# Weight preparation of an attention and ternary-weight FFN layer, put at other positions of the schedule (Trainium2, 8 cores)

### What is the reference?

```python
xn = layernorm(x)                                  # x: (8, 4096, 1024), no affine part
x  = x + attention(xn) + ffn(xn)

def attention(x):                                  # 8 heads of 256, latent rank 64
    q = x @ Wq.T
    kv_latent = x @ Wkv_down.T
    k, v = kv_latent @ Wk_up.T, kv_latent @ Wv_up.T
    return merge(softmax(q k^T * 256**-0.5) v) @ Wo.T   # every token sees all 4096

def weight_quant(w):                               # 4096 x 1024 weights
    scale = 1 / clip(mean(abs(w)), 1e-5)           # ONE mean over the whole matrix
    return clip(round(w * scale), -1, 1) / scale

def act_quant(x):                                  # one scale per token
    scale = 127 / clip(max(abs(x), axis=-1), 1e-5)
    return clip(round(x * scale), -128, 127) / scale

def bitlinear(x, w): return act_quant(x) @ weight_quant(w).T
def ffn(x):
    return bitlinear(silu(bitlinear(x, w_gate)) * bitlinear(x, w_up), w_down)
```

### Which lines change?

Only the positions of steps change; no step is added, removed or resized. Positions of the steps, before and after:

| step | before | after |
|---|---|---|
| sums of the gate weights | 156 to 272 | 72 to 171 |
| sums of the up weights | 277 to 503 | 178 to 356 |
| sums of the down weights | 508 to 734 | 364 to 542 |
| means (gate, up, down) | 277, 508, 740 | 180, 366, 552 |
| rounding of the gate slabs | 283 to 502 | 186 to 358 |
| rounding of the up slabs | 516 to 735 | 372 to 544 |
| rounding of the down weights | 746 to 832 | 558 to 697 |

The loads of the output weights stay at positions 94 to 143. The query products also stay: every fourth position up to 191.

```diff
--- before.py
+++ after.py
@@ -145,24 +145,24 @@
 MISC_G += [(Q_AT[i], ("q",) + Q_JOBS[i]) for i in range(30)]
 MISC_G += [(160 + 2 * i, ("mc", i)) for i in range(8)]
 MISC_G += [(64 * (n + 1) + 3, ("bias", n)) for n in range(NW)]
-MEAN_G = (277, 508, 740)
+MEAN_G = (180, 366, 552)
 MISC_G += [(MEAN_G[s], ("mean", s)) for s in range(3)]
 MISC = by_position(MISC_G)
 
 
 def abs_at(j):
     if j < 32:
-        return 156 + (15 * j) // 4
-    return 277 + (73 * (j - 32)) // 10 if j < 64 else 508 + (73 * (j - 64)) // 10
-
-
-SLAB_G = [283 + (146 * s) // 10 if s < 16 else 516 + (146 * (s - 16)) // 10 for s in range(32)]
+        return 72 + (32 * j) // 10
+    return 178 + (575 * (j - 32)) // 100 if j < 64 else 364 + (575 * (j - 64)) // 100
+
+
+SLAB_G = [186 + (115 * s) // 10 if s < 16 else 372 + (115 * (s - 16)) // 10 for s in range(32)]
 
 SLABS = [(s, half, c) for s in range(2) for half in range(2) for c in range(8)]
 
 
 def wd_tern_at(i):
-    return 746 + (28 * i) // 10
+    return 558 + (45 * i) // 10
 
 
 
@@ -172,10 +172,10 @@
 ABS_LOAD = by_position((FIRST if j < 3 else max(FIRST, abs_at(j - 3) + 1), j) for j in range(96))
 WD_ROUND = by_position((wd_tern_at(i), i) for i in range(32))
 WD_OUT = by_position((wd_tern_at(i) + 3, i) for i in range(32))
-WD_LOAD = by_position((742 + 2 * i if i < 3 else wd_tern_at(i - 3) + 4, i) for i in range(32))
+WD_LOAD = by_position((552 + 2 * i if i < 3 else wd_tern_at(i - 3) + 4, i) for i in range(32))
 TERN = by_position((SLAB_G[i] + 3 * (1 - k), (i, k)) for i in range(32) for k in (1, 0))
 TERN_OUT = by_position((SLAB_G[i] + 4, i) for i in range(32))
-SLAB_LOAD = by_position((200 + i if i < 2 else SLAB_G[i - 2] + 8, i) for i in range(32))
+SLAB_LOAD = by_position((168 + i if i < 2 else SLAB_G[i - 2] + 8, i) for i in range(32))
 WO_LOAD = by_position((94 + 7 * i, i) for i in range(8))
 Q_LOAD = by_position((64 * n - 46, n) for n in range(3, NW))
 Q_STORE = by_position((Q_AT[i] + 3, i) for i in range(30))
```

### Where does the old version spend its time?

One profiled execution on the slowest core, in us unless ns is written; L12 is line 12 of the kernel. 1 busy time (PEld: TensorE's weight loads), 2 busy tenths in 40 slices (PEclk: granted clock), 3 DMA queues, 4 the chain that ended last, 5 costly groups with the idle time before them and its releaser, 6 DMA issues.

```text
span 2847.9 us, 54496 instructions; the slowest of 8 cores (2819.2 to 2847.9 us)
## 1 busy us (share of the span) xinstructions
PE 2506.8 (88%) x15822; PEld 1070.3 (38%) x15942; DVE 2065.4 (73%) x2864; ACT 1670.9 (59%) x2453; POOL 941.6 (33%) x1313
## 2 busy tenths in 40 slices
PE   4698888988838999999999889999998999999998
PEld 2233222222213444444444444444444444444443
DVE  6755899888547777777777777777777777777753
ACT  4366888788725556555555555555555565555531
POOL 6211067666762223222222222222222222222220
PEclk9699999899969999999999999999999999999999
DMA  9444777666558777887777677777786777787732
GB/s 234 104 74 109 206 185 211 189 192 182 149 140 133 137 138 132 142 144 151 149 142 139 131 132 144 139 146 151 140 151 130 141 140 138 146 151 151 136 80 71
DMA packets 933950, 412.67 MB, mean 145 GB/s; under 512 B 887680, under 2 KB 888832, under 8 KB 929568
## 3 DMA queue, kind: packets, MB, share of 16 engines
q1 hardware_dynamic: 901168, 306.53, 56.4%
q0 software_dynamic: 32496, 102.64, 13.2%
HBM read 180.52 MB, written 24.82 MB: 72 GB/s over the span
## 4 chain that ended last, share of the span: by engine, by line
PE 48%; DVE 19%; issue 16%; ACT 8%; DMA 4%; POOL 4%; DVEq 1%; ACTq 0%; SPq 0%; POOLq 0%; another core or an unknown queue 0%
PE psF L799 12%; PE psF L764 8%; PE psF L775 8%; DVE smf L957 7%; PE psF L863 4%; PE psF L823 4%; DVE smf L899 3%; PE psF L849 3%; PE psF L836 3%; ACT stg L1199 2%; PE psF L687 2%; PE psF L662 2%; ACT ptb L1172 2%; DVE stg L1011 2%; ACT stg L1205 2%
## 5 line engine op out<-in xcount | busy, mean ns | idle before, releaser
L1172 ACT ACTIVATE ptb<-psF,smf 128x1024 bf16<-128x1024 f32 x640 | 710.5, 1112 | 755.3 <-DVE smf L957 750.6
L957 DVE TENSOR_REDUCE smf<-psF 128x1 f32<-128x1024 f32 x640 | 778.9, 1218 | 174.4 <-PE psF L863 172.8
L775 PE MATMUL psF<-w,xr 128*128 128x512 fp8e4 x2048 | 532.5, 382 | 25.4 <-DVE stg L1000 24.9
L899 DVE TENSOR_REDUCE smf<-psF 128x2 f32<-128x1024 f32 x384 | 457.4, 1219 | 122.0 <-PE psF L687 117.7
L799 PE MATMUL psF<-w,stg 128*128 128x512 fp8e4 x1984 | 505.5, 390 | 33.1 <-DVE stg L1000 32.8
L764 PE MATMUL psF<-w,xr 128*128 128x512 fp8e4 x2048 | 533.2, 382 | 0.0
L1223 ACT ACTIVATE ptb<-psF 128x512 bf16<-128x512 f32 x768 | 418.1, 606 | 131.7 <-PE psF L823 122.1
L1377 POOL TENSOR_TENSOR osb<-osb,smf 128x260 f32<-128x260 f32 x160 | 98.9, 618 | 728.8 <-ACT osb L1186 725.5
L1000 DVE SCALAR_TENSOR_TENSOR stg<-stg,psF 128x512 f32<-128x512 f32 x256 | 175.3, 685 | 220.4 <-ACT stg L1199 219.4
L823 PE MATMUL psF<-tb,lat_b 65*128 65x512 bf16 (+1 forms) x747 | 294.6, 398 | 44.6 <-ACT ptb L1223 42.4
L863 PE MATMUL psF<-lat_b,qd_b 64*128 64x512 bf16 x1280 | 253.4, 391 | 61.8 <-ACT ptb L1172 53.0
(11 more groups left out here) (109 smaller groups left out, 2183.1 us busy)
## 6 DMA issues: line engine op xcount, KB each, us to landing
stg<-WdT SPq DMA_DIRECT2D x64, 512.0 KB, 4.8
xr<-x POOLq DMA_DIRECT2D x33, 512.0 KB, 4.6
stg<-x SPq DMA_DIRECT2D x32, 512.0 KB, 7.1
stg<-WgT SPq DMA_DIRECT2D x32, 512.0 KB, 5.2
stg<-WgT POOLq DMA_DIRECT2D x16, 1024.0 KB, 7.8
stg<-WuT SPq DMA_DIRECT2D x32, 512.0 KB, 5.3
stg<-WuT POOLq DMA_DIRECT2D x16, 1024.0 KB, 6.9
stg<-x POOLq DMA_DIRECT2D x31, 512.0 KB, 6.2
```

Source lines behind the costliest of these rows:

```text
L775: m = pe.matmul(fbank(up_use(u)), xqT[tc % 2][:, dc * 128:(dc + 1) * 128], wu8[:, dc * NI + isl * 512: dc * NI + (isl + 1) * 512], start=( ...
L899: ve.tensor_reduce(mx[n % 2].rearrange("pp (x c) -> pp c x", c=8)[:, c, j * 2: j * 2 + 2], bank(slot_bank["s1", k1], 2).rearrange("pp (h k ...
L957: ve.tensor_reduce(negu[:, v % 32:v % 32 + 1], bank(slot_bank["unit", v], 2), axis=AX.X, op=ALU.max, negate=True).then_inc(*v_unit.up(v))
L1172: ac.activation(pr[r % 3][:, o:o + 1024], bank(slot_bank["unit", v], 2), AF.Exp, bias=negu[:, v % 32:v % 32 + 1]).then_inc(*a_unit.up(v))
```

### What were the times without the change?

| | before |
|---|---|
| median of 3 runs | 2862.06 us (2852.98 to 2927.17) |
| profiled execution, own time | 2849.48 us |
| its span, slowest core (core 4) | 2847.9 us |
| spans of the eight cores | 2819.2 to 2847.9 us |
| PE busy | 2506.8 us (88%) |
| DVE busy | 2065.4 us (73%) |
| ACT busy | 1670.9 us (59%) |
| POOL busy | 941.6 us (33%) |
| DMA | 412.67 MB, mean 145 GB/s |

### What happened to the run time?

The kernel now needs 0.92% less time.

The kernel after takes 2831.43 us (median of 4 runs, 2831.01 to 2833.29), against 2860.78 us before (4 runs). The ratio is 0.9908, with a 95% interval of 0.9887 to 0.9929: about 26 us, or 0.9%, faster. The medians differ by 29 us, because the one of before includes a slow run (2927.17 us) that the ratio leaves out. The profiled execution after took 2831.01 us, its cores 2802.7 to 2829.4 us. The profiled execution of before, 2849.48 us, was quicker than all four timed runs of that kernel, so the two traces differ by only 18 us on the mean of the cores.

A forecast was written before the change was run, and what follows sets the result against it. VectorE was taken to bound the attention by heads from 350 to 550 us, GpSimd its end. Terms -39 + 8 + 10 = -21 us gave 2840 us, between 2808 and 2874 us.

The forecast's parts named there:

- 39 us gained at the end of the attention by heads: Where GpSimd sets the pace: down weights' rounding leaves, the 35 us wait goes, some 4 us more; about 39 us gained.
- 8 us lost to VectorE's added work: Stretch VectorE bounds: about 24 down conversions add 18 us; sums leaving give back 8.5, slab conversions 2; 8 us net.
- 10 us lost to crowded DMA and GpSimd: Denser slabs and sums: DMA share 0.74 to about 0.94, GpSimd 135 to about 170 us; late landings and roundings cost 10.
- some 4 us: End stretch, beyond the 35 us wait: TensorE at the lower clock or first tanh waiting for the last piece; 4 us gained.
- gave back 8.5 us: About 7 VectorE sums of 1.209 us move to earlier positions, where VectorE is lightly loaded, giving back 8.5 us.
- VectorE sets the pace: From 350 to 550 us VectorE is busy 187.4 of 200 us, so whatever it does there is paid.
- 18 us gross: About 24 of 32 down-weight conversions, 0.742 us each, enter the stretch VectorE bounds: 18 us added.
- The strongest counter-case: DMA saturates; ScalarE's sums wait, holding exponentials; 96 sums cost about 1 us each, kernel 2920 us; slower by over 2%: 0.04.

### Why was the prediction right, and which of its terms were not?

The prediction was a small gain: 2840 us, between 2808 and 2874 us. The time is 2831.43 us. The prediction summed 39 us gained at the end of the attention by heads, 8 us lost to VectorE's added work and 10 us lost to crowded DMA and GpSimd. The gain and its cause came as foreseen; that the losses came out near their sum (23.0 us for 18) is in part luck, as they arose in other places.

**The main cause of the gain: the first tokens no longer queue behind the down weights on GpSimd.** GpSimd works in the order of the positions. Before, it rounded the down weights at positions 746 to 832, and there it was by far the busiest engine (69.3 of 83 us on core 4, TensorE 39.1). The first tokens' normalization stood behind those pieces on GpSimd and was done at 805.0 us; their scale then stood behind three conversions of down weights in VectorE's order, each of which waited for GpSimd, and was done at 816.2 us. ScalarE waited 35.2 us for it, and its next exponential, and with it TensorE (36.3 us), waited behind. The time from the last maximum of a pair of score products (the end of the stretch that VectorE paces) to the first gate product of the token loop fell from 81.3 to 42.1 us on the mean of the cores: 39.2 us, where the prediction said 39. With the down weights alone put back to their old positions it was 83.1 us again, with the same wait of 35.2 us, and the kernel took 2867.49 us, 36 us more. The token loop itself gained next to nothing: the time behind the first gate product was 2017.4 us before, 2015.2 us after and 2017.6 us with the down weights put back.

**The rest of the 39 us was mostly a second wait, and only in part the slow clock.** The prediction took 35 us from the wait on core 4 and added "some 4 us" for TensorE's lower clock and for a first tanh that waits. The mean of that wait over the cores is only 32.7 us (31.3 to 35.2), so 6.5 us are left to explain, and the agreement of 39 with 39.2 us is partly luck. TensorE also waited for a load of queries just ahead of its first gate product: 4.5 us on the mean of the cores, 3.8 us on core 4. The queue that issues this load works in order too: on core 4 it held loads of down weights until VectorE had freed their buffers (39.4 us in 13 waits), and issued the query load only at 826.7 us. With the down weights early this wait fell to 0.7 us, and with them alone put back it was 5.5 us (means of the cores).

The clock has a smaller part. In the 83 us of core 4 it was 0.75 on the mean, and 1.00 in the 42 us after, but for most of the time at the lower level TensorE had nothing to do. It had stood still since 781 us; its rows from 818.85 us on, core 4, start and duration first:

```profile
818.85 0.63 PE L823 MATMUL psF<-tb,lat_b 128*128 128x512 bf16 x1
...
819.27 0.63 PE L836 MATMUL psF<-ptb,latv_b 128*128 128x512 bf16 x1
...
819.70 0.63 PE L823 MATMUL psF<-tb,lat_b 128*128 128x512 bf16 x1
...
823.19 0.38 PE L823 MATMUL psF<-tb,lat_b 128*128 128x512 bf16 x1
...
823.40 0.38 PE L836 MATMUL psF<-ptb,latv_b 128*128 128x512 bf16 x1
```

After the idle time twelve products start 0.42 to 0.43 us apart (0.38 for the first), the lower of the two levels (1.2 GHz); at 823 us they start 0.21 us apart (2.4 GHz). By an estimate from these rows that cost some 2.4 us (eleven intervals of 0.21 us more). The Trainium skill, "TensorE: Matmul & The Clock Gate", section "Wait — 56ns, not 53.3ns?", gives 426.7 and 215.7 ns from start to start for 512 columns at the two levels; the trace agrees.

**The loss ahead of it: foreseen as 18 us, measured as 23.0 us, but by other ways.** The last pair maximum comes at 761.0 us instead of 738.0. Three steps of the prediction are to be told apart. Positions here are places in the common list of steps; the waits are means of the eight cores' traces.

- *The stretch with light load was not free.* The prediction gave back 8.5 us for sums that leave the crowded stretch for the positions before it, "where VectorE is lightly loaded". VectorE was. But two sums in three are ScalarE's, 1.26 us each (1.06 and 0.20), and ScalarE works in order. Behind them come its copies of the query products, which free the place in PSUM (the memory that TensorE writes its products to) that TensorE needs for its next products; TensorE, 93% busy there before, waited 15.0 us for these copies instead of 5.4 (8.2 and 6.8 us instead of 1.7 and 3.7), and only 0.2 us for exponentials. Positions 80 to 196 took 154.1 us instead of 137.2: 16.9 us lost, the largest single loss, and it was in no term of the sum. With ScalarE's gate sums cut to 64 columns 7.7 of these came back (146.9 us, against 154.6 on the same four cores); with their loads left out too, 12.7 (141.4 us). The loads had raised the DMA's share from 0.44 to 0.87 (150 to 250 us, core 0). They hardly held the sums (0.8 us), but ScalarE waited 3.2 us for earlier stores of the query products to land, which it did neither before nor with the loads of the sums left out. What makes the last 4 us was not tried.
- *VectorE did not bound the crowded stretch alone, once it was crowded: GpSimd's lag held it too.* The prediction read 187.4 of 200 us busy as "VectorE sets the pace". After, with denser work, it was busy 173.8 us of 200. From position 300 to 552 it waited 13.2 us for GpSimd's clipping of the slabs instead of 2.8, and TensorE waited 22.6 us for VectorE's results instead of 11.5: GpSimd's lag reaches TensorE through VectorE's order. With 21 of VectorE's sums cut from 1.21 us to 64 columns it was 12 us less busy in these 200 us, but waited 18.7 us for GpSimd; the kernel took 2832.09 us and position 552 came at 602.7 us instead of 601.9. The step comes nearer at positions 552 to 767, where VectorE is busy 96.9 us of the 100 from 600 us on: with the down weights' work put back out of that stretch it took 148.7 us, with it 159.1, so 10.4 us for what the prediction priced at 18 us gross. That run moved GpSimd's and the DMA's part along with VectorE's, so the share of each is not shown.
- *The crowding was the larger part.* "I put 10 us on that": positions 300 to 552 took 16.2 us longer. No single resource is behind it. Leaving out the sums' loads gave 4.2 us there (VectorE then waited 7.9 us for GpSimd instead of 13.2), cutting GpSimd's clipping of the slabs to 64 columns 5.4 us (6.3 us of such waits). What they leave is tied to the clock. Over 64 core traces of eight kernels this stretch takes 1.6 us longer for each 0.01 of mean clock (a straight line with one constant for each kernel, which leaves 2.8 us of scatter). At clock 1.00 the line puts before at 190 us, the four kernels with exactly the stretch of after at 200 to 203 us, and those without loads, with short clipping or with VectorE's short sums at 199, 197 and 197 us (each to within 1 to 2 us). So about 12 us come from denser work, of which the loads, GpSimd and VectorE each hold a part (leaving out two of them at once was not tried), and some 4 to 5 us go with a mean clock of 0.955 instead of 0.984. Whether the lower clock causes the slower pace or follows from it stays open.

The misses partly cancel: 16.9 and 16.2 us lost where 18 us in all was foreseen, and 9.8 us got back from position 552 on, where the up slabs no longer run, which was not counted either. The strongest counter-case, sums held by DMA at 1 us each, 96 us in all, did not come: DMA went to 0.80 in the crowded stretch on core 4, not to 0.94, and leaving out all but three of the sums' loads was worth about 15 us.

### What carries over to other kernels?

When an engine that works in order sits on the path only at a hand-over between stages, read what queues behind it there, on the other engines and on the queue that issues the loads. The worth of moving its work is about the longest single wait (here 31 to 35 us, by core) plus the short waits behind it (here 4 to 5 us for a late load) and the slow clock after the idle time (here some 2 us). The price of moving work forward is paid on every engine that the moved steps touch, not only on the one with the highest share: list ScalarE's, GpSimd's and the DMA's part of each moved step for the stretch where it lands, and take a stretch as free only if TensorE, or whatever is 90% busy there, waits for none of them. A share of 94% on one engine doesn't prove that it is the bound; where others stand at 67 to 88%, cutting that one's work may change nothing. Read what that engine waits for in the moments when it is not busy: here VectorE's waits for GpSimd, 2.8 us before and 13.2 after, told more than its share, which fell.

### What did the runs show of the hardware?

GpSimd's scaling of a 128x1024 f32 tile takes longer when VectorE converts a tile at the same time. Rows of before, core 4, start and duration first:

```profile
805.12 1.12 POOL L1326 TENSOR_SCALAR stg<-stg,smf 128x1024 f32<-128x1024 f32 x1 [0.17 <-POOL xr L1418]
...
807.55 0.69 DVE L946 TENSOR_SCALAR w<-stg 128x1024 fp8e4<-128x1024 f32 x1 [3.65 <-POOL stg L1328]
807.61 1.62 POOL L1326 TENSOR_SCALAR stg<-stg,smf 128x1024 f32<-128x1024 f32 x1 [0.17 <-POOL stg L1328]
```

Alone it took 1.12 us; started 0.06 us behind VectorE's 0.69 us, 1.62 us, so 0.50 us longer, while VectorE's took no longer. It also goes the other way round:

```profile
816.55 1.12 POOL L1326 TENSOR_SCALAR stg<-stg,smf 128x1024 f32<-128x1024 f32 x1 [0.17 <-POOL stg L1328]
...
816.85 1.37 DVE L946 TENSOR_SCALAR w<-stg 128x1024 fp8e4<-128x1024 f32 x1
```

Here GpSimd's began first and took its 1.12 us, and VectorE's, 0.30 us behind it, took 1.37 us instead of 0.69. In both the one that starts second pays. On core 4 two of the 32 conversions of down weights took over 1 us before, and eight after, which is why their mean rose from 742 to 838 ns. The Trainium skill, "GPSIMD Engine Reference", section "Specifications", says that GpSimd's interfaces to the on-chip memory are shared with VectorE and contend with some forms of its instructions; these rows fit that. By an estimate from them, GpSimd's 32 down pieces get up to 16 us dearer (32 times 0.50) when each is handed to VectorE as the next begins; the 25 of them in the 83 us of before took 1.48 us on the mean.

Transfers landed later where more of them ran: with the DMA's share up, loads of 512 KB of the up weights landed in a median of 7.5 us instead of 5.3 us, of the gate weights in 6.0 instead of 5.2 us, by the pages of the two kernels.
